# Selective scan on one Trainium2 core: dt.x.B by TensorE from turned dt.x and diagonals of B, and the sum over states by accumulating transposes

## The diff under test

The product dt.x.B is no longer made elementwise. TensorE transposes u = dt.x once per pair of channel tiles, ScalarE copies the result (uT) out, and per unit TensorE multiplies eight 128x128 blocks of uT by diagonal matrices that hold B of 128 tokens; the product lands in PSUM with channels on the partitions again. The diagonals are built by VectorE, GpSimd and ScalarE at the start, and again by ScalarE for the second half of the tokens. The sum over states is made by eight transposes per unit that accumulate in one PSUM area (zT), which ScalarE copies out once per pair and TensorE turns back; VectorE then adds D.x. The decay now lies in SBUF. State buffers go from four to three, buffers of the products with C from two to three, and the loops are unrolled.

```diff
@@ scan_front: B turned once, C alone goes to memory
-                sp.dma_start(bc_dram, bcn[RNK:R, :]).then_inc(s_out, 16)
+                sp.dma_start(c_dram, bcn[RNK + NST:R, :]).then_inc(s_out, 16)
...
+                for m in range(MT):
+                    i = pe.transpose(pq[:, m * R:(m + 1) * R], bcn[:, m * P:(m + 1) * P], cst[0:R, C_ID:C_ID + R])
+                i.then_inc(s_bt, 1)
...
+                dve.wait_ge(s_bt, 1)
+                dve.tensor_copy(bt[:], pq[:].rearrange("p (m r) -> p m r", r=R)[:, :, RNK:RNK + NST]).then_inc(s_dt, 1)
@@ selective_scan: buffers
     PR = CD // 2
+    KB = NH * PR
+    UNITS = KB * NST
     W = 2 * HALF
+    TB = HALF // P
+    RH, RP, LEAD, LAG = 3, 3, 2, 2
+    OUT_AT, BACK_AT, SKIP_AT, TURN_AT = 4, 5, 6, 9
+    BR = 4
     with ExitStack() as c:
-        bcb = sb(c, "ss_bc", [P, 2 * NST, HALF])
-        al = sb(c, "ss_al", [P, CD, NST])
+        crow = sb(c, "ss_c", [P, NST, HALF])
+        diag = sb(c, "ss_diag", [P, NST, TB, P])
         na = sb(c, "ss_na", [P, CD, NST])
         dd = sb(c, "ss_d", [P, CD])
-        dg = sb(c, "ss_dg", [P, 2, P])
-        dbx = [sb(c, f"ss_dbx{i}", [P, 2, HALF]) for i in range(2)]
-        us = sb(c, "ss_us", [P, 2, HALF])
-        dbp = [sb(c, f"ss_dbp{i}", [P, 2, HALF]) for i in range(2)]
-        hv = o[:].rearrange("p (i m) d -> p i (m d)", i=RH)
+        u = sb(c, "ss_u", [P, 2, HALF])
+        uT = [sb(c, f"ss_uT{i}", [P, 2, TB, P]) for i in range(2)]
+        da = [sb(c, f"ss_da{i}", [P, W]) for i in range(2)]
+        hv = o[:].rearrange("p (i m) d -> p i (m d)", i=RH + 1)
         hh = [hv[:, i, :] for i in range(RH)]
-        pr = [sb(c, f"ss_pr{i}", [P, 2, HALF]) for i in range(2)]
+        pr = [sb(c, f"ss_pr{i}", [P, 2, HALF])[:] for i in range(RP - 1)]
+        pr.append(hv[:, RH, :].rearrange("p (a t) -> p a t", a=2))
         wide = lambda name: c.enter_context(nc.psum_tensor(name, [P, W], F32))
-        da = [wide(f"ss_da{i}") for i in range(DA)]
-        u, yb = wide("ss_u"), wide("ss_y")
-        s_in = sem("ss_in")
-        s_bc = [sem(f"ss_bc_in{i}") for i in range(NST // 4)]
-        s_a, s_z, s_da, s_u, s_dbx, s_h = (sem("ss_a"), sem("ss_zero"), sem("ss_decay"), sem("ss_u_ready"),
-                                           sem("ss_dbx_ready"), sem("ss_h_ready"))
-        s_pr, s_y, s_dg, s_fin = sem("ss_prod"), sem("ss_summed"), sem("ss_diag"), sem("ss_done")
-        s_us, s_dbp = sem("ss_u_copied"), sem("ss_dbx_by_pool")
-        UH = PR * NST
-        BR = 4
-        NV = NST // BR * (BR - 1)
-        NP = NST // BR
+        dbx = [wide(f"ss_dbx{i}") for i in range(2)]
+        zT, tz = wide("ss_zT"), wide("ss_tz")
...
+        def wide_diag(eng, n):
+
+            return eng.tensor_tensor(diag[:, n], ident.unsqueeze(1).to_broadcast([P, TB, P]),
+                                     bt[:, 0:TB, n].unsqueeze(2).to_broadcast([P, TB, P]), ALU.mult)
@@ ScalarE
+                def decay(i):
+                    kk, n = divmod(i, NST)
+                    if i >= 2:
+                        act.wait_ge(s_h, i - 1)
+                    for a in range(2):
+                        k = tiles(kk).start + a
+                        src = dt[:, k, tokens(kk)].rearrange("p (b t) -> p b t", t=SEQ)
+                        out = da[i % 2][:, a * HALF:(a + 1) * HALF].rearrange("p (b t) -> p b t", t=SEQ)
+                        ins = act.activation(out[:, :, 1:], src[:, :, 1:], ACT.Exp, scale=na[:, k, n:n + 1])
+                    ins.then_inc(s_da, 1)
+
+                def copied(kk):
+                    act.wait_ge(s_ut, kk + 1)
+                    if kk >= 2:
+                        act.wait_ge(s_dbx, (kk - 1) * NST)
+                    for a in range(2):
+                        act.activation(uT[kk % 2][:, a].rearrange("p m d -> p (m d)"), tz[:, a * HALF:(a + 1) * HALF],
+                                       ACT.Copy).then_inc(s_us, 1)
+
+                def summed_out(kk):
+                    act.wait_ge(s_y, (kk + 1) * NST)
+                    for a in range(2):
+                        act.activation(u[:, a, :], zT[:, a * HALF:(a + 1) * HALF], ACT.Copy).then_inc(s_zs, 1)
+
+                def narrow_diag(half, n):
+                    for m in range(TB):
+                        ins = act.activation(diag[:, n, m, :], ident, ACT.Copy,
+                                             scale=bt[:, half * TB + m, n:n + 1])
+                    ins.then_inc(s_dact, 1)
+
+                copied(0)
+                decay(0)
+                decay(1)
+                for n in range(P_FIRST, NST):
+                    narrow_diag(0, n)
+                for i in range(2, UNITS):
+                    kk, n = divmod(i, NST)
+                    decay(i)
+                    if n == OUT_AT and kk:
+                        summed_out(kk - 1)
+                    if n == TURN_AT + 1 and kk + 1 < KB:
+                        copied(kk + 1)
+                    if kk == PR - 1:
+                        act.wait_ge(s_dbx, i + 1)
+                        narrow_diag(1, n)
+                summed_out(KB - 1)
@@ VectorE
-                    def inputs(k, n):
-                        dve.wait_ge(s_h, (k * NST) + (half * UH + n + DA - (1 if n else 0)))
-                        rows_landed(dve, half, n)
-                        dve.tensor_tensor(dbx[n % 2][:], two(u[:]), row(n), ALU.mult).then_inc(s_dbx, 1)
...
+                def dt_x(kk):
+                    if kk >= 2:
+                        dve.wait_ge(s_zt, kk - 1)
+                    elif kk:
+                        dve.wait_ge(s_ut, kk)
+                    dve.tensor_tensor(u[:], dt[:, tiles(kk), tokens(kk)], xc[:, tiles(kk), tokens(kk)], ALU.mult
+                                      ).then_inc(s_u, 1)
+
+                def scan(i):
+                    dve.wait_ge(s_da, i + 1)
+                    dve.wait_ge(s_dbx, i + 1)
+                    if i >= RH:
+                        dve.wait_ge(s_pr, i - RH + 1)
+                    dve.tensor_tensor_scan(hh[i % RH], da[i % 2][:], dbx[i % 2][:], 0.0, ALU.mult, ALU.add
+                                           ).then_inc(s_h, 1)
+
+                def skip(kk):
+                    dve.wait_ge(s_zt, kk + 1)
+                    for a in range(2):
+                        k = tiles(kk).start + a
+                        xv = xc[:, k, tokens(kk)]
+                        dve.scalar_tensor_tensor(out=xv, in0=xv, scalar=dd[:, k:k + 1],
+                                                 in1=tz[:, a * HALF:(a + 1) * HALF], op0=ALU.mult, op1=ALU.add
+                                                 ).then_inc(s_fin, 1)
+
+                dt_x(0)
+                for n in range(V_FIRST):
+                    wide_diag(dve, n).then_inc(s_dv, 1)
                 dve.wait_ge(s_in, 32)
+                for i in range(UNITS):
+                    kk, n = divmod(i, NST)
+                    scan(i)
+                    if n == SKIP_AT and kk:
+                        skip(kk - 1)
+                    if n == TURN_AT - 1 and kk + 1 < KB:
+                        dt_x(kk + 1)
+                skip(KB - 1)
+                dve.wait_ge(s_fin, 2 * KB)
@@ GpSimd
-                            if n % BR == 0:
-                                m = n + BR - 1
-                                if n == 0:
-                                    pool.wait_ge(s_us, k + (half * PR + 1))
-                                pool.wait_ge(s_h, base + (DA + m - 2 * BR + 1) if m >= 2 * BR else base + DA)
-                                rows_landed(pool, half, m - m % BR)
-                                pool.tensor_tensor(dbp[m // BR % 2][:], us[:], row(m), ALU.mult).then_inc(s_dbp, 1)
...
+                for n in range(V_FIRST, P_FIRST):
+                    wide_diag(pool, n).then_inc(s_dp, 1)
+                for i in range(UNITS):
+                    kk, n = divmod(i, NST)
+                    pool.wait_ge(s_h, i + 1)
+                    if n % BR == 0:
+                        pool.wait_ge(s_c[n // BR], 16 * (kk // PR + 1))
+                    if i >= RP:
+                        pool.wait_ge(s_y, i - RP + 1)
+                    pool.tensor_tensor(pr[i % RP], two(hh[i % RH]),
+                                       crow[:, n, :].unsqueeze(1).to_broadcast([P, 2, HALF]), ALU.mult
+                                       ).then_inc(s_pr, 1)
@@ TensorE
-                        pe.wait_ge(s_dg, k + (half * PR + 1))
-                        for a in range(2):
-                            i = pe.matmul(yb[:, a * HALF:(a + 1) * HALF], dg[:, a, :],
-                                          xc[:, bass.ds(k * 2 + a, 1), t].rearrange("p a t -> p (a t)"),
-                                          start=True, stop=False)
-                        i.then_inc(s_y, 1)
-                        for n in range(NST):
-                            pe.wait_ge(s_pr, base + (RH + n + 1))
-                            for a in range(2):
```

(122 more changed lines are left out.)

52 lines of the change are left out of this document (9 added, 43 removed).

## The computation

```python
def step(h, inp):
    x_t, dt_t, B_t, C_t = inp
    dA = jnp.exp(dt_t[..., None] * A)                      # [batch, 1024, 16]
    dBx = dt_t[..., None] * B_t[:, None, :] * x_t[..., None]
    h = dA * h + dBx
    y = jnp.einsum('bdn,bn->bd', h, C_t)                   # sum over 16 states
    return (h, y)
...
y = (ys + D_param[None, :, None] * xc) * jax.nn.silu(z)
```

## Baseline

| | |
|---|---|
| median of 3 runs | 2636.84 us (2635.39 to 2639.63) |
| profiled execution, its time and its span | 2640.62 us, 2638.8 us |
| busy over the span | PE 2313.2 us (88%), DVE 1935.8 (73%), ACT 1479.5 (56%), POOL 1270.1 (48%) |
| busy in 500 to 600 us, inside the scan stage | PE 69.37 us, DVE 99.28, ACT 45.34, POOL 89.88; granted TensorE clock 0.95 |
| last store of the scan stage's result into xc (ACT, L572) | starts at 616.97 us, 1.02 us |

### One profiled run, no edit

One profiled execution on the slowest core, in us unless ns is written; L12 is line 12 of the kernel. 1 busy time (PEld: TensorE's weight loads), 2 busy tenths in 40 slices (PEclk: granted clock), 3 DMA queues, 4 the chain that ended last, 5 costly groups with the idle time before them and its releaser, 6 DMA issues. The chain is left out here.

```text
span 2638.8 us, 34072 instructions
## 1 busy us (share of the span) xinstructions
PE 2313.2 (88%) x11172; PEld 1668.5 (63%) x11172; DVE 1935.8 (73%) x3129; ACT 1479.5 (56%) x3119; POOL 1270.1 (48%) x806
## 2 busy tenths in 40 slices
PE   5967676667756999999999999999999999779997
PEld 4532222224535677777777777777777777569996
DVE  4559998996454895685776775866866957688777
ACT  2344444444333885785866866966956857642221
POOL 1119888895232572463553643643634624442212
PEclk9988998998877999999999999999999999799999
DMA  2021030002003331322322322312312313301010
GB/s 81 26 81 49 0 111 16 0 0 84 17 32 100 102 109 57 95 92 64 103 69 72 112 72 67 118 57 79 121 52 81 107 57 95 102 25 49 25 49 33
DMA packets 112756, 175.47 MB, mean 66 GB/s; under 512 B 9617, under 2 KB 77585, under 8 KB 111569
## 3 DMA queue, kind: packets, MB, share of 16 engines
q1 hardware_dynamic: 112592, 173.42, 20.6%
HBM read 166.97 MB, written 6.42 MB: 66 GB/s over the span
## 5 line engine op out<-in xcount | busy, mean ns | idle before, releaser
L78 PE MATMUL mg_pb<-xTh,mg_wh 128*128 128x512 f32 x1152 | 479.8, 416 | 16.9 <-POOL mg_wl L1475 16.9
L1485 POOL TENSOR_TENSOR mg_y<-mg_hT,mg_sg 128x512 f32<-128x512 f32 x128 | 187.9, 1468 | 598.9 <-DVE mg_hT L1721 598.9
L79 PE MATMUL mg_pb<-xTl,mg_wh 128*128 128x512 f32 x1152 | 454.3, 394 | 0.0
L80 PE MATMUL mg_pb<-xTh,mg_wl 128*128 128x512 f32 x1152 | 452.8, 393 | 0.0
L667 PE MATMUL ss_y<-ss_pr,cst 128*128 128x512 f32 x512 | 279.7, 680 | 124.6 <-POOL ss_pr L649 124.5
L1669 DVE SCALAR_TENSOR_TENSOR mg_hT<-mg_pb,mg_cw,mg_hT 128x510 f32<-128x510 f32 (+2 forms) x432 | 318.7, 742 | 31.3 <-ACT mg_hT L1841 22.6
L649 POOL TENSOR_TENSOR ss_pr<-o,ss_bc 128x1024 f32<-128x1024 f32 x128 | 301.7, 2373 | 46.8 <-DVE o L618 25.5
L1696 DVE TENSOR_TENSOR mg_m<-mg_gb,mg_cb 128x384 f32<-128x384 f32 x512 | 265.7, 550 | 72.2 <-ACT mg_gb L1891 67.9
L667 PEld LDWEIGHTS ss_y<-ss_pr,cst 128*128 128x128 f32 x512 | 99.3, 211 | 305.4 <-POOL ss_pr L649 224.0
L549 ACT ACTIVATE ss_da<-dt,ss_na 128x510 f32 (+1 forms) x256 | 165.9, 680 | 207.9 <-DVE o L618 207.9
L78 PEld LDWEIGHTS mg_pb<-xTh,mg_wh 128*128 128x128 f32 x1152 | 217.5, 189 | 76.1 <-issue 19.2
(11 more groups left out here) (312 smaller groups left out, 5243.9 us busy)
## 6 DMA issues: line engine op xcount, KB each, us to landing
mg_abc<-acs_rows SPq DMA_DIRECT2D x256, 256.0 KB, 3.5
mg_ws<-in_w_in SPq DMA_DIRECT2D x72, 512.0 KB, 4.0
ss_bc<-bc_rows SPq DMA_DIRECT2D x16, 1024.0 KB, 6.4
mg_wos<-in_w_out SPq DMA_DIRECT2D x64, 256.0 KB, 3.7
ff_ws<-in_w SPq DMA_DIRECT2D x7, 1024.0 KB, 4.7
x<-in_x SPq DMA_DIRECT2D x16, 256.0 KB, 5.2
ip_ws<-in_w_in SPq DMA_DIRECT2D x8, 512.0 KB, 3.6
ff_w2s<-in_w SPq DMA_DIRECT2D x7, 512.0 KB, 5.9
```

What stands on the lines that cost most here:

```text
L78: pe.matmul(out, lhs[0], rhs[0], start=start, stop=False)
L79: pe.matmul(out, lhs[0], rhs[1], start=False, stop=False)
L80: return pe.matmul(out, lhs[1], rhs[0], start=False, stop=stop)
L1485: pool.tensor_tensor(yb[:, p % RING, t], hT[s % 2][:, t], sg[s % 2][:, t], ALU.mult).then_inc(s_y2, 1)
```

## Measured

Run time went down by 1.6%.

The changed kernel takes 2594.81 us (median of 4 runs, 2594.51 to 2599.41) against 2638.24 us in the same series; the ratio is 0.984, with a 95% interval of 0.983 to 0.986. That is 43 us less. The profiled execution took 2594.54 us, its span is 2592.7 us.

The account below looks back on a forecast made before the run. TensorE was to bound the scan at 2.64 us per unit: 338 us for 128 units, plus 14 for turns and some 4 for diagonals, ending the stage near 553 instead of 618 us. That takes off 65 us: 2572 us, range 2542 to 2612.

Parts of the forecast that it names:

- TensorE becomes the limit at 2.64 us per unit: Selective scan: 8 float32 matmuls at 0.22 us plus 8 transposes at 0.11 per unit; 128 units take 338 us.
- A record of 128 columns with a fresh weight load costs 0.11 us: TensorE in the scan: a record costs 0.11 us, a float32 matmul with two records 0.22 us.
- The way to a slower kernel that the prediction named, 4.2 us per unit: Each narrow float32 matmul record takes 0.21 us, a weight load's length; about 2775 us; chance of slower 0.09.
- A granted clock of 0.95 could cost 17 us: Lesser harm: clock of 0.95 instead of 1 on the scan stage, then bound by TensorE, costs 17 us.
- VectorE bounds the kernel before, GpSimd is just under it: Old scan: VectorE sets the pace with 128 scans of 2.27 us and 96 products of 1.22; GpSimd just under.
- Two turns per pair, 14 us in all: TensorE's turning in and back in the scan: 8x16x0.11 = 14 us.
- The start: Changes little: no wait for broadcast B rows, 24 ScalarE diagonal blocks before the third decay, about 9 us; third scan near 196.
- 4 us for ScalarE's diagonals of the second half: Some 4 us where ScalarE makes them: 1.5 us beside 1.36 of decay in each of 16 units.
- The scans end near 546 us and the stage near 553: From the third scan near 196 us, 126 units end near 546, the stage near 553 instead of 618; 65 us off.
- Were TensorE free, GpSimd and VectorE would give 2545 us: Without TensorE's limit in the scan, GpSimd and VectorE at 2.44 us per unit would give 2545 us.

Follow-up runs that it names:

- the float32r kernel: Respread order (copy, skip and turn issued later) with turned dt.x and diagonals as float32r, one record per product, rounded operands; 2546.40 us, 0.966 to the kernel before.

## Afterwards

### Why the prediction was right in its side and mechanism, and 22 us too generous

The kernel went from 2638 to 2595 us, 43 us less; the prediction was 65 us less, 2572 us, with a range that holds the result. The main cause of the gain: the elementwise product dt.x.B left VectorE (96 products of 1.22 us) and GpSimd (32 of 2.35 us), so that the time from scan to scan fell from 3.28 to 2.96 us on average (2.66 in the steady state). With these products cut to almost nothing in the kernel before, and nothing put in their place, it took 2576 us (2562 to 2587), 62 less. The main cause why it was not more: TensorE now needs 2.66 us per unit and is busy for 95% of the stage. With half of TensorE's products left out, in a better order (copy of the turned dt.x, skip and turn issued later), the kernel took 2548 us.

A unit is one state of 128x1024 elements, 128 in all; a pair is 16 units on the same two channel tiles and the same half of the tokens.

- **TensorE becomes the limit at 2.64 us per unit.** Right. The timeline shows 2.66 us: sixteen records of products in 1.78 us and eight transposes in 0.88. It was shown both ways: with 0.84 us per unit added (the old sum by 512-column matmuls with the identity) the kernel took 2673 us, slower than before the change; with 0.89 us per unit taken off (half of the products left out) it fell by 33 us against the same order with all of them.
- **A record of 128 columns with a fresh weight load costs 0.11 us, not the 0.21 us that a load lasts in the trace.** Right, read from the distance of neighbours and not from durations. The way to a slower kernel that the prediction named, 4.2 us per unit, did not occur.
- **A granted clock of 0.95 could cost 17 us.** It did not occur: from 190 to 550 us the clock was 1.00.
- **VectorE bounds the kernel before, GpSimd is just under it.** Right, but the "just under" weighed more than it sounded. With VectorE's 96 products cut to almost nothing the kernel before lost only 9 us; with GpSimd's 32 cut as well it lost 62. The change relieved both at once. Moving VectorE's share alone would have had 9 us, by that run, to set against TensorE's price; that it would not have paid is a conclusion from it and was not built.
- **Two turns per pair, 14 us in all.** Right: 0.88 us each.
- **The start.** Nearly right: the third scan began at 193.5 us, 196 was forecast. Putting the start's diagonals between the decays brought 5 us in the better order, 4 from first to last scan.
- **4 us for ScalarE's diagonals of the second half.** Somewhat too much: in the trace they lengthen two changes of pair by 1.2 us each, 2.4 us in all, and without them the median was the same (2594.8 us).
- **The scans end near 546 us and the stage near 553.** This is the step that failed: the last scan ended at 564.5 us and the stage at 573. The sum had the pace and TensorE's own work at a change of pair, but not that the engines block each other there. A pair takes 47.45 us, where 16 x 2.66 + 2 x 0.88 = 44.3; seven times 3.1 us are 22 us, the size of the whole error (65 forecast, 43 measured); the smaller misses of the other terms nearly cancel. ScalarE's copy of the turned dt.x stood ahead of the next decays in its order and waited for TensorE; VectorE's skip waited 2.1 us for the turn back; dt.x came between scans. With the copy issued two units later the time fell by 7 us, and with skip and turn moved as well by 14 us, to 2581 us; from first to last scan it was 16 us less.
- **Were TensorE free, GpSimd and VectorE would give 2545 us.** The time is right: with half of the products, or with one record per product, the kernel took 2548 and 2546 us. Part of that is luck. These kernels have the better order, and GpSimd's products follow each other every 2.33 us over long stretches instead of the 2.44 forecast. The forecast also kept the 18 us of turns and diagonals, which nothing in that case puts on the path; waits at the changes of pair and a dt.x of up to 4.85 us stand in their place, so that the scans come 2.57 and 2.59 us apart on average.

After the reordering 5 to 6 us of the 22 are left: 0.8 us per pair, the pause of TensorE behind a dt.x that has become longer (2.17 us). That is read from the trace of the reordered kernel and was not tried alone. Nor was the share of the new buffers in the gain.

### What to carry to other kernels

When an engine is 99% busy and its neighbour 90%, work out what the neighbour needs per unit, its waits included, before counting on the first one's relief: here the relief of VectorE alone was worth 9 us, and of VectorE and GpSimd 62. Price moved matrix work from the distances between records on a timeline, then look separately at every place where the order of one engine's queue makes it wait for another (copies for the next block ahead of work for this one), and issue such copies later: two units later gave 7 us here. A transposing accumulation is half the price of a float32 matmul with the identity (0.88 against 1.72 us for 128x1024 elements), and pays off when TensorE is the limit: with the old sum the change was a loss, while in the kernel before, where TensorE was not the limit, the transposes alone gave 6 us.

### What the runs showed of the hardware

A record of 128 moving columns with a fresh 128-column weight load took 0.11 to 0.12 us in every form: each of two records of a float32 matmul (sixteen in 1.78 us), a float32 transpose (eight in 0.88), and a float32r matmul (eight in 0.95, a start after a wait included), although float32r moved 512 columns in 0.23 us. That points to the load, though no run took it apart from a fixed cost of each record; a float32r product in three records, to keep the precision, would by this cost more than the two float32 records (0.33 against 0.22 us, an estimate). The Trainium skill, "TensorE: Matmul & The Clock Gate", section "LDWEIGHTS (loading the stationary operand)", states that a load takes its columns divided by 1.2 in nanoseconds, which makes an estimate of 107 for 128 columns. The distance of the records agrees, with 0.11 us; the duration that the trace gives a load, 0.19 us, does not.

VectorE's dt.x, whose two inputs lie in SBUF, took 1.23 us at the start of the kernel before, with GpSimd idle, and up to 9.9 us in the same kernel with light products of VectorE and the sum by transposes, in a stretch in which GpSimd made three products in 6.96 us without a gap. In the kernels with the new order, where it writes SBUF too, it took 1.43 us for the most part in the changed kernel, 2.17 in the one with copy, skip and turn moved, and up to 4.85 us (median 2.89) in the float32r kernel, where GpSimd has hardly a gap. It slows GpSimd too; the timeline of that kernel shows two GpSimd products in 5.65 us beside it, where two take 4.70 elsewhere:

```profile
210.61 5.65 POOL L640 TENSOR_TENSOR ss_pr<-o,ss_c 128x1024 f32<-128x1024 f32 x2
210.81 3.25 DVE L595 TENSOR_TENSOR ss_u<-dt,xc 128x1024 f32<-128x1024 f32 x1
```

The scans, one of whose inputs lies in PSUM, kept 2.25 to 2.29 us in these kernels, and VectorE's products of the kernel before, with u in PSUM, 1.21 to 1.23. The Trainium skill, "GPSIMD Engine Reference", section "Specifications", says that GpSimd's interfaces to SBUF are shared with VectorE and contended by VectorE instructions with two SBUF inputs; the trace agrees, with 1.23 us alone and up to 9.9 beside GpSimd. It is one more reason to keep such an instruction rare, or one of its inputs in PSUM.

The granted TensorE clock differed much between these kernels, and where TensorE was not the limit a low clock did no visible harm. The kernel before with the sum by transposes, by stretch (the clock is the third number from the end):

```profile
250.00:350.00 100.00, 59.18 (x256) 45.59 (x256) 99.24 (x58) 45.43 (x71) 93.24 (x40) 0.63 0.03 10
400.00:450.00 50.00, 27.28 (x120) 21.90 (x120) 49.62 (x29) 21.79 (x33) 44.04 (x19) 0.57 0.00 0
```

These are means over two levels, 0.5 (1.2 GHz) and 1 (2.4 GHz). They are 0.57 to 0.63 with TensorE 55 to 59% busy in these stretches, against 0.90 to 0.93 with 68 to 71% in the kernel before and 1.00 with 93 to 96% in the changed one (200 to 500 us); the kernel with the lower clock was nevertheless 6 us faster than the kernel before.
